# A two-layer conditioned mixture-of-experts kernel: inputs laid out by transfer, low-rank terms in fp16 passes, routed loops written out

## The diff under test

The arrays handed to the kernel are laid out so that each transfer reads one block of memory, and the small inputs (the condition twice, both biases, both routers) come in one first transfer of 192 bytes per partition; ScalarE issues no transfer any more. The low-rank factors are split into fp16 parts and multiplied in three passes; ScalarE makes the high parts and scales the base weight, VectorE makes the low parts. VectorE's small scalings and some router work change places in its order, as do ScalarE's copies of token rows. The rolled loops of the routed stage are written out on TensorE, VectorE and ScalarE. The last load of `x` is three transfers in place of one.

```diff
-        rin = sb("rin", [P, 2, KT, E], F32)
-        ycol = sb("ycol", [P, GH * B], F32)
+        tiny = sb("tiny", [P, small.shape[1]], F32)
+        ends = [0, GH * B, GH * B + 2 * KT, GH * B + 2 * KT + 2 * KT * E, small.shape[1]]
+        ycol, b_in, rin, ercol = (tiny[:, a:b] for a, b in zip(ends, ends[1:]))
+        b_in = b_in.rearrange("p (l k) -> p l k", l=2)
...
-        lbw = sb("lbw", [P, 2, D], F32, second)
+        las = sb("las", [P, 2, D], F16, second)
+        lbw = sb("lbw", [P, 2, 2, D], F16, second)
...
@@ -362,32 +366,26 @@
 
             return i * 8 + (16 - 8 * par)
 
-        def run_tiles(eng, step, ahead, beside=None):
-
-            for s in range(-2, 3):
-                step(s, s % 2)
-            pairs = (TILES - 3 - ahead) // 2
-            with eng.Fori(0, pairs) as j:
-                step(j * 2 + 3, 1)
-                step(j * 2 + 4, 0)
-            for s in range(3 + 2 * pairs, TILES):
+        def run_tiles(step, beside=None):
+
+            for s in range(-2, TILES):
                 step(s, s % 2)
                 if beside is not None:
                     beside(s)
 
         @block.sync
         def _(sp):
-            sp.dma_start(ycol[:], cond_gt).then_inc(sm["s_y"], 16)
+            sp.dma_start(tiny[:], small).then_inc(sm["s_small"], 16)
             for k in range(KT):
                 for h in range(GH):
-                    sp.dma_start(wc_in[:, h, k], wc[:, h, k]).then_inc(s_wc[h * KT + k], 16)
+                    sp.dma_start(wc_in[:, h, k], wc[h, k]).then_inc(s_wc[h * KT + k], 16)
             sp.dma_start(mask_in[:], mask).then_inc(sm["s_mask"], 16)
 
             def load_x(c):
-                sp.dma_start(x_in[c], xT[:, :, c * S:(c + 1) * S]).then_inc(s_xin[c], 16)
+                sp.dma_start(x_in[c], xT[c]).then_inc(s_xin[c], 16)
 
             def load_w0(j):
-                sp.dma_start(w0_in[j], w0[:, :, j * PW:(j + 1) * PW]).then_inc(s_w0in[j], 16)
+                sp.dma_start(w0_in[j], w0[j]).then_inc(s_w0in[j], 16)
 
             load_x(0)
             load_x(1)
@@ -396,10 +394,11 @@
             load_x(3)
             load_w0(1)
             sp.wait_ge(sm["s_mixed"], B)
-            sp.dma_start(x1[:, 0:TPB], x[:, 0:TPB]).then_inc(s_x1[0], 16)
+            sp.dma_start(x1[:, 0:TPB], x[0]).then_inc(s_x1[0], 16)
             load_w0(2)
...
-            sp.dma_start(x1[:, TPB:NT], x[:, TPB:NT]).then_inc(s_x1[1], 16)
+            for c in range(1, B):
+                sp.dma_start(x1[:, c * TPB:(c + 1) * TPB], x[c]).then_inc(s_x1[1], 16)
 
             sp.wait_ge(sm["s_h"], B * KT)
...
 
             act.wait_ge(sm["s_pool"], 2)
             nc.scalar.activation(exp_warm[:], ident[0:1, 0:1], ACT.Exp)
-            act.wait_ge(s_wc[0], 16)
-            act.dma_start(b_in[:, 0], bias0).then_inc(sm["s_small"], 16)
-            act.dma_start(b_in[:, 1], bias1).then_inc(sm["s_small"], 16)
-            act.dma_start(rin[:, 0], router).then_inc(sm["s_small"], 16)
-            act.dma_start(rin[:, 1], gate).then_inc(sm["s_small"], 16)
-            act.dma_start(ercol[:], cond_er).then_inc(sm["s_small"], 16)
-            act.wait_ge(sm["s_small"], SMALL)
-            nc.scalar.activation(rs[:, :, :, HI], rin[:], ACT.Copy, scale=SW).then_inc(sm["s_rsp"], 1)
+            act.wait_ge(sm["s_small"], 16)
+            nc.scalar.activation(rs[:, :, :, HI], rin, ACT.Copy, scale=SW).then_inc(sm["s_rsp"], 1)
 
             def exps(n, tiles, scale):
...
+            def lora_hi(b):
+                if b >= 2:
+                    act.wait_ge(sm["s_lora"], b - 1)
+                nc.scalar.activation(lbw[:, b % 2, HI], lb[:], ACT.Copy,
+                                     scale=er_sc[:, b:b + 1]).then_inc(sm["s_lbhi"], 1)
+
+            act.wait_ge(sm["s_lw"], 48)
+            nc.scalar.activation(las[:, HI], la[:], ACT.Copy, scale=SW).then_inc(sm["s_lahi"], 1)
+            act.wait_ge(sm["s_ersc"], 1)
+            lora_hi(0)
+            lora_hi(1)
+            nc.scalar.activation(wb_in[:], wb_in[:], ACT.Copy, scale=SWC).then_inc(sm["s_wbsc"], 1)
 
             def wl_hi(b):
                 act.wait_ge(sm["s_wlf"], b + 1)
@@ -620,14 +626,19 @@
                     add_bias(0)
                     add_bias(1)
                 if m == 1:
-                    act.wait_ge(s_x1[1], 16)
+                    act.wait_ge(s_x1[1], 16 * (B - 1))
                     act.wait_ge(sm["s_r0"], 2)
-                if m == 3:
-                    act.wait_ge(sm["s_r0"], 3)
+                if m in (3, 5):
+                    copy_rows((m - 3) // 2, (0, 1))
                 if m + 1 < TWO:
+                    if m == 3:
+                        act.wait_ge(sm["s_r0"], 3)
                     add_bias(2 * m + 2)
                     add_bias(2 * m + 3)
-                if m >= 3 and m % 2 == 1:
+                if m in (3, 5):
+                    copy_rows((m - 3) // 2, (2, 3))
+                    lora_hi((m + 1) // 2)
+                if m == TWO - 1:
                     copy_rows((m - 3) // 2)
                 split_piece(2 * m + 1)
 
...
 
             dve.wait_ge(sm["s_pool"], 2)
             link(nc.vector.tensor_reduce(stack[:], ident[:].rearrange("p (q m) -> p m q", m=Q), AX.X, ALU.add))
-            dve.wait_ge(sm["s_y"], 16)
+            dve.wait_ge(sm["s_small"], 16)
             nc.vector.tensor_tensor(mix[:], stack[:].unsqueeze(1).to_broadcast([P, GH * B, Q]),
-                                    ycol[:].unsqueeze(2).to_broadcast([P, GH * B, Q]),
+                                    ycol.unsqueeze(2).to_broadcast([P, GH * B, Q]),
                                     ALU.mult).then_inc(sm["s_mix"], 1)
-            dve.wait_ge(sm["s_mask"], 16)
-            masked(0)
-            dve.wait_ge(sm["s_small"], SMALL)
             nc.vector.tensor_scalar(b_sc[:, 0], b_in[:, 0], SH0, None, ALU.mult)
             nc.vector.tensor_scalar(b_sc[:, 1], b_in[:, 1], SH1, None, ALU.mult).then_inc(sm["s_bsc"], 1)
-            masked(1)
+            nc.vector.tensor_scalar(er_sc[:], ercol, LORA_SCALE * SWC, None, ALU.mult).then_inc(sm["s_ersc"], 1)
             dve.wait_ge(sm["s_rsp"], 1)
             parts = rs[:].rearrange("p l k a e -> p (l k) a e")
-            nc.vector.scalar_tensor_tensor(parts[:, :, LO], rin[:].rearrange("p l k e -> p (l k) e"), SW,
+            nc.vector.scalar_tensor_tensor(parts[:, :, LO], rin.rearrange("p l k e -> p (l k) e"), SW,
                                            parts[:, :, HI], ALU.mult, ALU.subtract).then_inc(sm["s_rsp"], 1)
-            masked(2)
-            masked(3)
+            dve.wait_ge(sm["s_mask"], 16)
+            for b in range(B):
+                masked(b)
             h_lo(0, 0)
 
             def each(a, tiles):
...
@@ -812,13 +821,16 @@
             def lora_scaled(b):
                 if b >= 2:
                     dve.wait_ge(sm["s_lora"], b - 1)
-                nc.vector.tensor_scalar(lbw[:, b % 2], lb[:], ercol[:, b:b + 1], LORA_SCALE * SWC, ALU.mult,
-                                        ALU.mult).then_inc(sm["s_lbw"], 1)
+                dve.wait_ge(sm["s_lbhi"], b + 1)
+                nc.vector.scalar_tensor_tensor(lbw[:, b % 2, LO], lb[:], er_sc[:, b:b + 1], lbw[:, b % 2, HI],
+                                               ALU.mult, ALU.subtract).then_inc(sm["s_lbw"], 1)
 
             def wl_sum(b):
 
                 dve.wait_ge(sm["s_lora"], b + 1)
-                nc.vector.scalar_tensor_tensor(wl[:, b % 2], wb_in[:], SWC, lora_bank(b)[:], ALU.mult,
+                if b == 0:
+                    dve.wait_ge(sm["s_wbsc"], 1)
+                nc.vector.scalar_tensor_tensor(wl[:, b % 2], lora_bank(b)[:], 1.0 / SW, wb_in[:], ALU.mult,
                                                ALU.add).then_inc(sm["s_wlf"], 1)
...
                     if m == 0 and j == 2:
-                        dve.wait_ge(sm["s_lw"], 48)
+                        dve.wait_ge(sm["s_lahi"], 1)
+                        nc.vector.scalar_tensor_tensor(las[:, LO], la[:], SW, las[:, HI], ALU.mult,
+                                                       ALU.subtract).then_inc(sm["s_lalo"], 1)
                         lora_scaled(0)
                         lora_scaled(1)
-                    if m == 1 and j == 0:
-                        take_logits(0, 2, PARTS[2])
                     if m in (1, 3) and j == 2 - m // 2:
                         shares0((m + 1) // 2, PARTS[(m + 1) // 2])
                     if j == 0 and m >= 3 and m % 2 == 1:
@@ -867,6 +879,7 @@
                     lora_scaled((m + 1) // 2)
                 if m == 0:
                     take_logits(0, 1, PARTS[1])
+                    take_logits(0, 2, PARTS[2])
                 if m in (0, 2):
                     largest(PARTS[m // 2 + 1])
                     second(PARTS[m // 2 + 1])
...
@@ -1206,9 +1219,11 @@
                     pe.wait_ge(sm["s_wlf"], b)
                 if b >= 2:
                     pe.wait_ge(sm["s_rows"], (b - 1) * TPB)
+                if b == 0:
```

(79 more changed lines are left out.)

## The program it belongs to

```python
def _L0_cond_ref(x, y, weight, mask, bias):
    masked_w = weight * mask[None, :, :]
    w_bot = jnp.einsum('bg,got->bot', y, masked_w)
    return jnp.einsum('bnt,bot->bno', x, w_bot) + bias

def _L0_ffn_ref(hidden_states, router_w, expert_weights):
    ...   # softmax over 8 logits, best two; every expert is one 256x256 matrix
    out = ((combined + remap_bias) * weights).sum(axis=0)

def _L1_cond_ref(x, w, W_base, b_base, As, Bs):
    out = jnp.einsum('btc,oc->bto', x, W_base) + b_base
    h = jnp.einsum('btc,erc->bter', x, As)              # 8 experts, rank 16
    lora = jnp.einsum('bter,eor,be->bto', h, Bs, w)
    return out + lora * SCALING

def _L1_ffn_ref(...):
    # two shared experts on every token, and the best two of eight routed ones
    _swiglu = lambda x, wg, wu, wd: jax.nn.silu(x @ wg) * (x @ wu) @ wd    # F = 352
    ...
    return shared + routed

x = x + _L0_ffn_ref(_L0_cond_ref(x, cond_8, ...), ...)
x = x + _L1_ffn_ref(_L1_cond_ref(x, cond_8, ...), ...)
```

## Baseline

| what | value |
|---|---|
| time, median of 3 runs | 356.31 us (356.02 to 356.91) |
| time of the profiled execution | 356.88 us |
| span of the profile | 355.1 us |
| TensorE busy | 347.4 us (98%) |
| TensorE weight loads | 217.4 us (61%) |
| VectorE busy | 238.5 us (67%) |
| ScalarE busy | 171.0 us (48%) |
| GpSimd busy | 147.7 us (42%) |
| granted TensorE clock | 1.0 of full speed in every stretch |
| data moved by all transfers | 47.42 MB, mean 134 GB/s |

### Its profile

How to read it: one execution, slowest core, us unless ns; L and a number is a source line. 1 busy time by engine, 2 the same in 40 slices (tenths; PEclk the granted TensorE clock), 3 DMA queues, 4 the chain that set the end, 5 groups by cost and what they waited for, 6 DMA issues and landing times.

```text
span 355.1 us, 7989 instructions
## 1 busy us (share of the span) xinstructions
PE 347.4 (98%) x2738; PEld 217.4 (61%) x2739; DVE 238.5 (67%) x616; ACT 171.0 (48%) x290; POOL 147.7 (42%) x252
## 2 busy tenths in 40 slices
PE   7999999999999999999999999999999999999996
PEld 3544444455455454567458777777777777766655
DVE  1279889997765764789985555555555555655696
ACT  1176558558558548534541333333343333324493
POOL 4049485656646644000013356565555555422000
PEclk9999999999999999999999999999999999999999
DMA  7996232552443421010005344444355343212963
GB/s 205 379 389 222 59 102 78 158 160 74 143 137 101 137 78 61 1 61 0 2 1 180 111 135 164 152 159 160 123 172 181 118 160 126 64 44 51 347 227 118
DMA packets 21961, 47.42 MB, mean 134 GB/s; under 512 B 3120, under 2 KB 12080, under 8 KB 21808
## 3 DMA queue, kind: packets, MB, share of 16 engines
q1 hardware_dynamic: 17760, 37.63, 31.0%
q0 software_dynamic: 3456, 9.44, 8.4%
q10 hardware_dynamic: 720, 0.02, 0.1%
HBM read 29.25 MB, written 8.91 MB: 107 GB/s over the span
## 4 chain that ended last, share of the span: by engine, by line
PE 75%; DVE 15%; ACT 4%; issue 3%; DMA 2%; SPq 0%; DVEq 0%; ACTq 0%
PE bank L1137 54%; PE bank L1148 7%; PE bank L1309 4%; PE bank L1412 4%; DVE x L845 3%; PE bank L1387 2%; DMA x<-wc 2%; DVE prod L1026 2%; PE bank L1163 2%; DVE yg L940 1%; ACT w1s L641 1%; ACT sil L652 1%; DVE acts L1034 1%; PE bank L1225 1%; ACT acts L666 1%
## 5 line engine op out<-in xcount | busy, mean ns | idle before, releaser
L1137 PE MATMUL bank<-w0s,hs 128*128 128x512 f16 x384 | 86.5, 379 | 0.2 <-DVE x L845 0.2
L508 POOL TENSOR_TENSOR w1s<-piece,w1s 128x170 f16<-128x170 f32 x128 | 60.5, 512 | 43.8 <-ACT piece L601 43.8
L845 DVE SCALAR_TENSOR_TENSOR x<-bank,coef,x 128x256 f32<-128x256 f32 x128 | 54.7, 477 | 16.9 <-PE bank L1137 16.6
L517 POOL DMA_INDIRECT rows<-token_store,row_in x36 | 35.1, 974 | 74.5 <-DVE row_in L971 45.3
L1137 PEld LDWEIGHTS bank<-w0s,hs 128*128 128x128 f16 x384 | 37.1, 98 | 42.6 <-DVE x L845 0.6
L1137 PE MATMUL bank<-hs,w1s 128*128 128x512 f16 x264 | 59.4, 379 | 0.3 <-DVE prod L1026 0.2
L1137 PE MATMUL bank<-w1s,rT 128*128 x336 | 54.5, 313 | 0.0
L523 POOL DMA_INDIRECT results<-yb,row_out x36 | 35.8, 994 | 39.5 <-ACT yb L690 37.4
L1137 PEld LDWEIGHTS bank<-hs,w1s 128*128 128x128 f16 x264 | 25.2, 98 | 29.2 <-DVE prod L1026 1.3
L684 ACT ACTIVATE ract<-prod 128x352 f16<-128x352 f32 x36 | 17.9, 497 | 51.8 <-DVE prod L1109 31.9
L1137 PEld LDWEIGHTS bank<-w1s,rT 128*128 128x128 f16 x336 | 31.7, 98 | 14.6
(11 more groups left out here) (178 smaller groups left out, 494.8 us busy)
## 6 DMA issues: line engine op xcount, KB each, us to landing
piece<-w SPq DMA_DIRECT2D x16, 680.0 KB, 3.9
xrow<-w1s SPq DMA_DIRECT2D x8, 704.0 KB
xrow<-w1s SPq DMA_DIRECT2D x8, 384.0 KB
w1s<-results SPq DMA_DIRECT2D x6, 512.0 KB, 10.0
x<-wc SPq DMA_DIRECT2D x4, 512.0 KB, 7.1
w1s<-xT SPq DMA_DIRECT2D x4, 512.0 KB, 11.2
w1s<-w SPq DMA_DIRECT2D x4, 512.0 KB, 10.6
token_store<-xrow SPq DMA_DIRECT2D x4, 512.0 KB, 2.9
```

Source lines behind the costliest of these rows:

```text
L508: ins = nc.gpsimd.tensor_tensor(w1s[:, LO, at], piece[:, i % 2, part], w1s[:, HI, at], ALU.subtract)
L517: pool.indirect_dma_start(rows[:, i % 2], None, token_store, bass.IndirectOffsetOnAxis(row_in[:, slot_tile(i):slot_tile(i) + 1], 0)).then_ ...
L845: nc.vector.scalar_tensor_tensor(x1[:, t], bank[(n + a) % 4][:, h * D:(h + 1) * D], coef[:, t, e:e + 1], x1[:, t], ALU.mult, ALU.add).then ...
L1137: mm = nc.tensor.matmul(out_ap, l, r, start=(i == 0), stop=(i == len(terms) - 1))
```

## Expected

The prediction took TensorE to bound the kernel nearly everywhere the change acts. It summed 0.3 (loops) + 0.3 (start) + 0.7 (low-rank) - 0.3 (VectorE and ScalarE) = 1.0 us less, 355.3 us, range 353.4 to 356.9 us.

## Measured

The edit hardly moved the run time (-0.33%).

The changed kernel takes 355.16 us (median of 22 runs, 353.88 to 356.85), the kernel before in the same runs 356.31 us (355.87 to 356.91). The ratio is 0.9967, with a 95% interval of 0.9958 to 0.9976: 1.15 us less. The profiled execution took 354.64 us with a span of 352.8 us.

A forecast was written before the change was run, and what follows sets the result against it.

The forecast's parts named there:

- the first weight landing earlier: At the start, where TensorE waits for the conditional weight: an earlier landing moves everything behind it, 0.3 us gained.
- the written-out loops: Routed stretch, 204 to 310 us: writing out three engines' loops gives back 0.3 of the 0.69 us TensorE idles.
- shorter low-rank products: Low-rank term on TensorE: six fp16 matmuls take 0.69 us in place of 0.86 us; four groups save 0.7 us.
- the work of VectorE and ScalarE: Low-rank preparation: VectorE's extra operations and ScalarE's base-weight scaling and high halves, charged 0.3 us together.
- equal bytes in equal runs of 4 KB change little: First transfers: bytes and 4 KB runs per partition stay the same, only memory spacing closes up; part of the 0.3 us.
- The small transfers that it also counted on: At the start: five small transfers of ScalarE's queue go, counted within the 0.3 us for the earlier landing.
- three operations of 0.42 us: VectorE, 37.5 to 78 us: two scalings of 1.09 us become three operations of 1.27 us together, 0.2 us more.
- The feared stalls for instructions: Routed stretch, way to a slower time: written-out loops stall TensorE 0.5 us in each of seven turns, giving 358.6 us.

## Afterwards

### Why the prediction was right in its sum and wrong in its parts

The prediction was 355.3 us, 1.0 us less than before; the kernel took 355.16 us, 1.15 us less. Its sum had four terms: 0.3 us for the first weight landing earlier, 0.3 us for the written-out loops, 0.7 us for shorter low-rank products, and 0.3 us charged for the work of VectorE and ScalarE that these need. Only the 0.7 us came near what was measured, and the largest cause was not in the sum. That the total came out is luck.

**The main cause was left out: the order of two engines' work.** The change also moves ScalarE's copies of token rows, two of each four now ahead of the bias additions, and takes the last router logits earlier on VectorE. The prediction named neither. With that order alone put into the kernel before, it took 355.02 us against 356.2 us, ratio 0.9972 (0.9962 to 0.9981), which is the size of the whole gain; what the layout gave (0.8 us), the written-out loops (0.3 to 0.5 us lost) took back for the most part. With the order alone undone in the changed kernel, it took 356.9 us, more than the kernel before. The mechanism stands in the traces: ScalarE waited 4.17 us for VectorE's shares with the copies behind that wait, while TensorE needed the banks that the copies empty. The profile of the kernel before showed it, in its list of waits (TensorE for the copy of token rows, 0.4 us) and in its chain near 78 us, shares to bias to copies to transposes, 77.2 to 79.3 us. The step that failed was to price only what the change removes or adds and not what it moves. The 0.4 us alone would have sized it too small. TensorE waited there twice, for the copy of the first row and then of the second: from the start of the logits' matmuls to the next expert matmuls it took 1.65 us before (77.90 to 79.55) and 0.85 us after (77.17 to 78.02). With TensorE's wait of 0.2 us for the logits, which the earlier logits on VectorE remove, that makes the 1.0 us by which layer 0's experts became shorter (99.22 to 98.21 us). The two moves were never run apart; this split is read from the traces.

**The start: the right mechanism, sized too small.** The prediction gave 0.3 us to an earlier landing of the first weight. With the old layout put back the kernel lost 0.76 us (355.80 against 355.04 us; 0.5 us by the median spans). TensorE began the projection at 12.7 to 12.9 us in place of 13.7 us, mainly for two reasons: it could start on the first piece 0.3 to 0.5 us earlier, and the second wait of 0.32 us went. The four pieces took 7.1 us from issue to landing before (median), 5.3 us after and 7.2 us with the old layout alone put back. The prediction held that equal bytes in equal runs of 4 KB change little. From 1 to 6 us the transfers moved 249 GB/s with the runs next to each other and 161 GB/s with them 16 KB apart. The step that failed was to hold their distance in memory for nearly free. The small transfers that it also counted on were kept merged in that run, and it lost the lead all the same.

**The low-rank product: the saving was right, the charge against it too small.** The prediction gave TensorE 0.7 us for four products and charged 0.3 us. A product did fall from 0.86 to 0.66 us, 0.8 us for four. But with the fp32 product put back and all else as changed the kernel took 355.03 us (ratio to the kernel before 0.9975, 0.9959 to 0.9990, against 0.9967, 0.9958 to 0.9976, for the changed kernel), so no net gain shows. VectorE's share was sized at three operations of 0.42 us and measured 2.0 us (0.62 and 1.37; 1.8 us in a second trace) against 0.9 to 1.1 us for the fp32 scalings, in the stretch where VectorE was busy 36.78 of 40.50 us already; TensorE then waited for it 0.45 and 0.75 us, against 0 and 0.17 us with fp32. The chain of waits through layer 0's experts (36 to 134 us) ran over TensorE's expert matmuls for 85% with the fp32 product and for 59% with the fp16 passes, where it runs through VectorE for much of the rest. The term that was mis-sized is the charge: 0.3 us for work that cost about as much as the 0.8 us saved.

**The written-out loops: a gain was forecast, a loss measured.** The prediction took 0.3 us of the 0.69 us for which TensorE sat idle from 204 to 310 us. Most of that idle time, two gaps of 0.32 us behind copies that VectorE began 0.7 us late, was chance of the one execution: two other kernels with rolled loops show no such gap (TensorE busy 105.94 and 105.82 of 106.00 us), and the changed kernel with its loops rolled again took 354.74 us against 355.04 us. With the loops alone written out the kernel before took 356.68 us against 356.2 us, ratio 1.0023 (1.0012 to 1.0035). The larger part of the loss lies in the span (medians of 354.8 against 354.4 us, and of 353.3 against 353.0 us in the changed kernel), the rest beyond it: the 62 runs of the kernel before that were timed beside the experiments took 1.70 to 1.84 us beyond the span, and the six with rolled loops in the changed kernel 1.73 to 1.78 us, while kernels with written-out loops took mostly 1.7 to 2.1 us and up to 3.3 us in some runs. The wider scatter of the changed kernel (3.0 us against 1.0 us) is in its spans too, which go from 352.1 to 355.1 us. Where in the span the written-out loops lose was not found. The feared stalls for instructions, 0.5 us in each of seven turns, did not come: the trace with written-out loops has TensorE busy 105.94 of 106.00 us there. (No row stood behind the 0.5 us, and added to the 355.3 us they make 358.8 us, not the 358.6 us that the prediction gave.) The Trainium skill ("Runtime: NRT & Kernel Launch", section on instruction fetch mechanics) says that a taken branch whose target lies outside the two pages held stalls the fetch, and that this is one reason why kernels prefer full unrolling. No stall of TensorE at the loop's branch shows in the rolled kernels beyond the two gaps of one execution, and the times go the other way here (356.68 us written out, 356.2 us rolled); the measurement decides.

**The sum.** By the times: about 1.2 us gained by the order, 0.8 us by the layout, nothing by the fp16 passes, 0.3 to 0.5 us lost by the loops; that makes 1.5 to 1.7 us where 1.15 to 1.3 us was measured. By the median spans the parts fit better: 1.1 us (354.4 to 353.3), 0.5 us (353.8 to 353.3), nothing, and a loss of 0.3 to 0.4 us make 1.2 to 1.3 us, and the span fell by 1.3 us (354.6 to 353.3). So part of the misfit lies in the time beyond the span, which scatters in the kernels with written-out loops. The prediction's 1.0 us came near because two gains that it missed, 1.2 us for the order and 0.5 us more for the layout, nearly cancel with two terms that it had too high, 0.4 us for the passes and 0.6 to 0.8 us for the loops.

**What stays open.** With the old order the changed kernel lost 1.9 us by the medians (1.7 us by the median spans), and only 1.1 us of it shows in the stretch of layer 0's experts of its one trace. That execution also took 2.7 us beyond its span. Why written-out code costs time, in the span and beyond it, and more in some kernels than in others, was not found out; nor why two of VectorE's parts for the fp16 passes took 1.37 us together, where two operations of the kind that the forecast went by take 0.84 us.

### What to carry to other kernels

Price what a change moves as well as what it adds: where an engine's order puts work that another engine needs behind a wait for a third, the idle time in front of that wait (here 4.17 us on ScalarE) is where a move can pay, and the chain of waits shows the place. Before an operation is made cheaper on the busiest engine, look at which engine prepares its operands: a product 0.2 us shorter gained nothing here because VectorE, busy for nine tenths of that stretch, had to make the parts. Gaps of a few tenths of a us in one trace of a long loop are not yet a cost of the loop; a second execution tells.

### What the runs showed of the hardware

The distance in memory between the runs of a transfer (one run per partition) mattered with their length and the bytes unchanged: with 4 KB per partition, the DMA engines, 72 to 78% busy, moved 249 GB/s where the runs followed each other and 156 to 161 GB/s where they lay 16 KB apart, over the first 5 us of the transfers. Later the difference was small, though the new layout there also had runs of 4 KB in place of 2 KB: 413 GB/s from 8.4 to 13.8 us, against 378 GB/s before and 404 GB/s with the old layout alone put back.

The time that an execution takes beyond its span differed with the form of the loops: 1.70 to 1.84 us in 62 runs of the kernel with rolled loops, 1.83 to 2.74 us in 11 runs of the same kernel with its loops written out.
